# Graph attention with a residual norm: 36 transposes of the identity while the batch statistics are finished

**Profiler page.** One profiled execution on the slowest core, in us unless ns is written; L12 is line 12 of the kernel. 1 busy time (PEld: TensorE's weight loads), 2 busy tenths in 40 slices (PEclk: granted clock), 3 DMA queues, 4 the chain that ended last, 5 costly groups with the idle time before them and its releaser, 6 DMA issues.

```text
span 1150.6 us, 35887 instructions
## 1 busy us (share of the span) xinstructions
PE 1107.6 (96%) x15236; PEld 898.2 (78%) x15236; DVE 1087.3 (94%) x1058; ACT 919.5 (80%) x1345; POOL 498.7 (43%) x508
## 2 busy tenths in 40 slices
PE   5989999999999999999999999999999999999992
PEld 4667777778888888888888888888888888888872
DVE  4789999999999999999999999999999999999996
ACT  3668888888888888888888888888888888888870
POOL 1314444446400550081046037055091636397996
PEclk9999999999999999999999999999999999999997
DMA  9037777679888888888888888888888888888851
GB/s 297 2 115 247 249 249 242 223 226 321 271 260 258 257 268 262 257 255 269 262 258 269 262 263 262 270 257 265 259 257 270 257 267 257 266 257 267 268 153 37
DMA packets 147392, 279.34 MB, mean 243 GB/s; under 512 B 5472, under 2 KB 15328, under 8 KB 147232
## 3 DMA queue, kind: packets, MB, share of 16 engines
q1 hardware_dynamic: 145040, 273.43, 77.6%
q0 software_dynamic: 1040, 3.41, 0.9%
q10 hardware_dynamic: 1152, 0.20, 0.1%
HBM read 272.83 MB, written 4.19 MB: 241 GB/s over the span
## 4 chain that ended last, share of the span: by engine, by line
PE 93%; DVE 3%; issue 2%; ACT 1%; POOL 0%; ACTq 0%; DVEq 0%; POOLq 0%
PE pt_ps L652 19%; PE adj_t L614 10%; PE sc L593 10%; PE sc L594 10%; PE sc L597 10%; PE acc_j L623 8%; PE acc_i L623 7%; PE acc_j L627 6%; PE acc_i L627 5%; PE acc_j L626 1%; PE acc_j L625 1%; PE acc_i L626 1%; PE pt_ps L569 1%; PE acc_i L625 1%; DVE p_j L459 1%
## 5 line engine op out<-in xcount | busy, mean ns | idle before, releaser
L441 DVE TENSOR_TENSOR f_b<-f_b 128x1024 f16<-128x1024 f32 x272 | 389.8, 1434 | 0.0
L368 ACT COPY p_t<-pt_ps 128x512 f32<-128x512 f32 x480 | 257.3, 588 | 132.9 <-PE pt_ps L652 132.9
L354 ACT ACTIVATE f_b<-sc 128x512 f32<-128x512 f32 x544 | 324.7, 598 | 36.1 <-PE sc L597 17.4
L448 DVE SCALAR_TENSOR_TENSOR p_i<-adj_t,f_b 128x1024 f32<-128x1024 bf16 x272 | 330.5, 1215 | 8.1 <-DVE f_b L441 5.0
L359 ACT ACTIVATE f_b<-f_b,cols 128x1024 f32<-128x1024 f32 x272 | 313.5, 1152 | 8.9
L459 DVE SCALAR_TENSOR_TENSOR p_j<-ring,f_b 128x1024 f32<-128x1024 f32 x240 | 305.8, 1274 | 0.0
L652 PE MATMUL pt_ps<-ident_f,p_j 128*128 128x128 f32 x1920 | 257.0, 277 | 1.4 <-DVE p_j L459 1.4
L288 POOL TENSOR_TENSOR rden<-acc_s,minus_one 128x4 f32<-128x4 f32 x13 | 14.1, 1082 | 455.2 <-DVE acc_s L472 444.6
L593 PE MATMUL sc<-xt 128*128 128x512 f16 x544 | 206.7, 380 | 1.2 <-DVE xt L414 1.2
L652 PEld LDWEIGHTS pt_ps<-ident_f,p_j 128*128 128x128 f32 x1920 | 205.9, 141 | 1.9 <-DVE p_j L459 1.8
L594 PE MATMUL sc<-xt 128*128 128x512 f16 x544 | 206.6, 380 | 0.0
(11 more groups left out here) (108 smaller groups left out, 1532.1 us busy)
## 6 DMA issues: line engine op xcount, KB each, us to landing
ring<-in_adj_dram SPq DMA_DIRECT2D x256, 1024.0 KB, 5.5
res<-in_x_dram SPq DMA_DIRECT2D x8, 512.0 KB, 7.4
out_dram<-res POOLq DMA_DIRECT2D x13, 256.0 KB, 3.6
out_dram<-res SPq DMA_DIRECT2D x1, 768.0 KB, 4.1
wt<-in_L_gnn_Wt_dram ACTq DMA_DIRECT2D x1, 64.0 KB, 5.7
w<-in_L_gnn_W_dram ACTq DMA_DIRECT2D x2, 32.0 KB, 5.9
b<-in_L_gnn_b_dram ACTq DMA_DIRECT2D x2, 32.0 KB, 6.1
cols<-in_L_gnn_gamma_dram ACTq DMA_DIRECT2D x1, 0.5 KB, 2.9
```

The lines of the kernel that those rows point to most:

```text
L354: nc.scalar.activation(f_b[:, u % NF, h * GW:(h + 1) * GW], sc[(2 * u + h) % NSC][:, :], ACT.Tanh, scale=0.5 / (HS * HS)).then_inc(tanh_do ...
L441: tt(f.bitcast(F16)[:, 0::2], f, f.bitcast(BF16)[:, 1::2], ALU.subtract).then_inc(split_done, 1)
L448: stt(out=p_i[:, u % 2, :], in0=adj_t[:, :], scalar=0.0, in1=f_b[:, u % NF, :], op0=ALU.is_gt, op1=ALU.mult).then_inc(masked_i, 1)
```

**Timings so far.**

| what | value |
|---|---|
| time, median of 3 runs | 1151.32 us (1149.25 to 1151.93) |
| profiled execution: its own time | 1152.48 us |
| profiled execution: span | 1150.6 us |
| PE (TensorE matmul) busy | 1107.6 us, 96% |
| DVE (VectorE) busy | 1087.3 us, 94% |
| ACT (ScalarE) busy | 919.5 us, 80% |
| POOL (GpSimd) busy | 498.7 us, 43% |
| chain that ended last, by engine | PE 93%, DVE 3%, issue 2%, ACT 1% |

**Task.**

```python
mean, var = jnp.mean(H, axis=0), jnp.var(H, axis=0)
Hn = (H - mean) * rsqrt(var + BN_EPS) * gamma + beta
Hx = Hn @ Wt + bt
e  = sigmoid(Hx @ Hx.T)
Am = where(ceil(A * 0.01) > 0, e, NEG_FILL); Am[idx, idx] = 1.0
Aw = softmax(Am, axis=1)
out1 = leaky_relu(Hn @ W1 + b1)
out2 = leaky_relu(Aw @ (Hn @ W2 + b2))
x = layernorm(x + concatenate([out1, out2], -1))
```

**Modification.** Between the last transpose of x and the wait for the batch statistics, TensorE transposes its float32 identity matrix 36 times into the first 128 columns of `acc_j`. Nothing reads these columns before `project(1)` overwrites them.

```diff
     NSC, NF = 3, 4
+    WARM = 36
     LAG = 3
...
                 t.then_inc(xt_ready, 1)
+
+            for _ in range(WARM):
+                nc.tensor.transpose(acc_j[:, 0:P], ident_f[:, :], ident_f[:, :])
             pe.wait_ge(bn_step, 8)
             pe.wait_ge(xt_copied, NG)
             mm(acc_i[:, 0:2 * DH], bn_bb[:, :], w12[:, :], start=True, stop=True)
```

**After the run.** Run time stayed within half a per cent, down by 0.28%.

With the change the kernel takes 1146.92 us (median of 9 runs, 1146.05 to 1149.2); the kernel before took 1150.68 us (9 runs, 1149.25 to 1151.93). The ratio is 0.9972, with a 95% interval of 0.9962 to 0.9983: 0.28% faster, or 0.0028 x 1150.68 = 3.2 us (2.0 to 4.4); the two medians lie 3.76 us apart, which is within that interval. The profiled execution took 1147.77 us, its span is 1145.9 us.

The account below looks back on a forecast made before the run. Bound by a serial hand-over: TensorE idles 4.63 us awaiting `bn_bb`, then the first projections run at half speed. Gains of 2.85 and 0.4 us less some 0.2 leave 3.0 us: 1148.3 us, range 1146.0 to 1150.6.

Parts of the forecast that it names:

- The gap bounds, and the transposes fit into it: TensorE idles 4.63 us until `bn_bb` is made; 36 transposes, likelier 4 to 4.5 us, begin near 20.5, end near 25.0.
- The term of the overrun: Before the first bias matmul: transposes outlasting the wait for `bn_bb` would cost at most a few tenths of a microsecond.
- The clock stays full if TensorE works through the gap: At the first projections: with TensorE busy through the wait, the clock, before at half from 25.1 us, stays full.
- The sum: First projections: two save 2.85 us (6.35 to 3.50), first bias matmul 0.4, some 0.2 is taken back; leaves 3.0 us.
- a small overrun or a wait on VectorE: Around the first projections: transposes ending late or TensorE waiting on VectorE takes back some 0.2 us of the gain.
- Nothing later swallows the gain: Behind the projections: stages follow one another, the chain is 93% TensorE, nothing anchored to absolute time swallows the 3.0 us.
- The way in which it could have ended not faster: In the gap: non-overlapping transposes take 10 us, end 5.3 us late, about 1153.4 us; slower by over 0.2%: chance 0.04.
- The second low stretch of the clock: Near 69 to 72 us: a later stretch of low clock stays as it is or moves by a microsecond either way.

**Why the prediction was right, and where a term was off.**

The change was forecast to save 3.0 us, to 1148.3 us, by keeping TensorE's clock full while it waits for the batch statistics. It took 1146.92 us against 1150.68, and the ratio of 0.9972 means 3.2 us (2.0 to 4.4). Of the 1.4 us between 1148.3 and 1146.92 us, 0.64 us is the base: the forecast started from 1151.32 us, the median of three runs, where nine gave 1150.68. The main cause of the outcome is the clock: without the transposes the granted clock fell to half at about 24.8 us and stayed there until 31.6 us, so that the bias matmuls and the first two projections, all on the chain that ended last, took 32.51 - 25.14 = 7.37 us. With them it stayed full, and the same work took 29.36 - 25.14 = 4.22 us, 3.15 us less.

All six traces bear this out, one execution each. Between 20 and 1100 us the granted clock is half in at most two stretches, one near 25 us and one near 70 us. Together they last some 10.2 us in the kernel before, with the 36 transposes at the program's end and with 18 transposes, some 3.4 us with 36 and with 72 transposes in the gap, and some 13.6 us with the 36 behind the wait. By an estimate from these rows, 6.8 us less at half clock are worth up to 3.4 us of TensorE's work, and 3.4 us is the lead of the change at the first flush of row sums.

Point by point:

- The gap bounds, and the transposes fit into it. Forecast from eight transposes in 1.09 us: 4 to 4.5 us, ending near 25.0 us, with an overrun of at most a few tenths. Measured: 4.09 us, ending at 24.43 us, no overrun. The bias matmul started at 25.14 us in both kernels, since VectorE's last step of the statistics released it in both. The term of the overrun was mis-sized, by a few tenths: it is zero.
- The clock stays full if TensorE works through the gap: 1.00 instead of 0.50 from 25.1 to 26 us. The Trainium skill says in "TensorE: Matmul & The Clock Gate", Part 1, that "the default state is throttled, and activity releases the throttle". This case's traces agree: the clock stayed at 1.00 with the gap filled and fell to 0.50 with it idle. The two levels that it names, 1.2 and 2.4 GHz, are the 0.50 and 1.00 of the windows.
- The sum: 2.85 us were expected from two projections and 0.4 us from the first bias matmul, less 0.2 us for a small overrun or a wait on VectorE. Measured: 2.74 us and, for both bias matmuls together, 0.41 us. The first bias matmul gave only 0.31 us (0.80 to 0.49); the other 0.10 us came from the second, which the sum left out, so that the 0.4 came out partly by luck. The wait on VectorE was there, in two places: the pair that opens the first projection took 0.97 us on the chain instead of 0.86, as the next weight load waited 0.37 us for the bias from VectorE, and the pair that opens the third took 1.06 us instead of 0.86, as the next weight load waited 0.43 us for VectorE to read the first projection out of the bank `acc_i`. Behind the latter the lead was 33.37 - 30.42 = 2.95 us, against the 3.0 us forecast.
- Nothing later swallows the gain: 3.06 us were left at the first scores behind the projections (60.74 against 63.80 us) and 3.4 us at the first flush of row sums (263.5 against 266.9 us).
- The way in which it could have ended not faster, transposes into the same columns that don't overlap, at 0.277 us each, didn't happen. A record did last 0.273 us, but one followed the other every 0.11 us.
- The second low stretch of the clock was said to stay as it is or to move by a microsecond. In the trace of the change it is as long as before, some 3.4 us, and lies 4.2 us earlier, 1.1 us more than the first scores do. Three of the other kernels' traced executions had some 6.8 us there, and with the transposes moved to the program's end the lead over the kernel before fell by 1.1 us from 1.47 us. The step holds for the change's own trace, where the stretch did not grow; that it varies in length was not foreseen, so that it stayed short there is in part luck. How often it is long in the timed runs can't be seen from single profiles.

Four runs tie the gain to this cause. With the same 36 transposes at the end of the program, so that the gap was idle again, the clock fell again and the kernel took 1150.56 us, as before the change (0.9996, 0.9987 to 1.0004): placed there, the same instructions bring nothing. With 18 transposes, an idle gap of 2.67 us remained, and the kernel took 1149.13 us, 1.4 us (0.5 to 2.4) less than before; in its traced execution, which took 1150.61 us, the clock still fell, at about 25.6 us. With 72, the clock stayed full, but the bias matmul started 2.87 us late and the kernel took 1150.76 us: overrun eats the gain. With the 36 placed behind the wait for the statistics, they began at half clock, took 6.54 us instead of 4.09, all of it on the chain, and the kernel took 1154.68 us (1.0030, 1.0020 to 1.0041): the same instructions at almost the same place in the stream, ahead of the projections, don't bring the gain.

**What to carry to other kernels.**

Where TensorE waits on a chain of short VectorE and GpSimd steps and the work behind the wait is on the chain that ended last, compare its matmuls with the same ones later, and read the granted clock beside them: that the same pair took 1.92 us at half clock and 0.86 us at full clock was the whole finding here. Filler work placed ahead of the wait is free as long as it ends before the awaited result (here 24.43 us before 25.14 us), and the part that overruns costs nearly its full length (2.87 us late at the bias matmul, 2.77 us at the first scores, with 72). So size it by the gap that the trace shows, at the duration of the same instruction at full clock; half as many brought 1.4 of the 3.2 us, twice as many none.

**What was not expected of the hardware.**

- The clock fell after TensorE had resumed work. With 18 transposes the engine was idle from 22.5 to 25.19 us; the first bias matmul still ran at full speed (0.49 us), and the clock went to half only at about 25.6 us. From the end of the transposes to the fall it took about 3.0 us there and 4.3 us in the kernel before; it was 4.6 us with the transposes at the end of the program and 2.8 us with them behind the wait.
- The low stretches near 25 us and near 70 us lasted some 3.4 us in some executions and some 6.8 us in others, though the instructions up to there were the same: with the transposes at the end of the program the first took 3.4 us and the second 6.8 us, in the kernel before it was the other way round. The Trainium skill says in "TensorE: Matmul & The Clock Gate", Part 1, that the moment at which the clock comes up differs from run to run of the same kernel. These rows are in line with it: it came up at 31.6 us in the kernel before and at 28.5 us with the transposes at the end, in one execution of each. A single trace is therefore no measure of what a low stretch costs.
- The windows read PEclk 1.00 from the start of the kernel before, yet its single transposes of x took 0.42 us until about 14 us, as long as those at half clock behind the wait did, and 0.27 us from then on. So the durations of like instructions belong beside the granted clock; and nothing but transposes had run on TensorE when its matmuls came to full speed.
